# Slot tables written anew in a two-layer cross-attention kernel, with one-hot operations ahead of the eighth slot's maxima and fourteen identity products a group

**Profiler page.** One profiled execution on the slowest core, in us unless ns is written; L12 is line 12 of the kernel. 1 busy time (PEld: TensorE's weight loads), 2 busy tenths in 40 slices (PEclk: granted clock), 3 DMA queues, 4 the chain that ended last, 5 costly groups with the idle time before them and its releaser, 6 DMA issues.

```text
span 243.9 us, 8270 instructions
## 1 busy us (share of the span) xinstructions
PE 204.4 (84%) x3220; PEld 163.3 (67%) x3220; DVE 199.1 (82%) x342; ACT 180.0 (74%) x386; POOL 175.7 (72%) x255
## 2 busy tenths in 40 slices
PE   3713889899879998999799979997999799999673
PEld 1111657677656886698668867786778677889562
DVE  7689765548775999699969998799959997777994
ACT  3442689989977889878977998889867969586511
POOL 6998339248749655997499939994796479687680
PEclk9975699999967999999999999999999999999999
DMA  6499844553464366224733365416111120301003
GB/s 195 116 263 231 197 112 104 167 164 105 122 165 116 90 189 179 61 62 137 197 107 94 98 175 149 113 37 187 47 37 36 20 51 6 111 3 48 0 0 89
DMA packets 32741, 26.68 MB, mean 109 GB/s; under 512 B 3146, under 2 KB 30522, under 8 KB 32702
## 3 DMA queue, kind: packets, MB, share of 16 engines
q1 hardware_dynamic: 31110, 24.82, 37.6%
q10 hardware_dynamic: 1592, 1.32, 2.7%
HBM read 11.09 MB, written 2.12 MB: 54 GB/s over the span
## 4 chain that ended last, share of the span: by engine, by line
PE 33%; DVE 19%; ACT 16%; issue 15%; POOL 11%; DMA 3%; ACTq 2%; POOLq 0%; SPq 0%; DVEq 0%
PE ps_tok L801 5%; ACT probs L1163 5%; DVE negm L1407 4%; PE ps_prep L736 3%; DVE s L1504 3%; PE ps_l L855 3%; PE ps_b L681 2%; PE ps_prep L819 2%; PE ps_a L703 2%; ACT kv L1147 2%; DVE prod L1445 2%; DMA kst<-k 2%; ACTq L1112 2%; PE ps_prep L745 2%; ACT tn L1232 2%
## 5 line engine op out<-in xcount | busy, mean ns | idle before, releaser
L1407 DVE TENSOR_REDUCE negm<-ps_a 128x8 f32<-128x1024 f32 x60 | 73.0, 1217 | 13.2 <-PE ps_a L703 13.2
L1163 ACT ACTIVATE probs<-ps_b 128x1024 f32<-128x1024 f32 x64 | 65.0, 1015 | 8.0 <-PE ps_b L681 7.0
L703 PE MATMUL ps_a<-kst,qst 62*128 62x128 bf16 x480 | 24.9, 225 | 11.8 <-DMA kst<-k 7.3
L681 PE MATMUL ps_b<-qst,kst 64*128 64x128 bf16 x512 | 25.8, 221 | 3.3 <-ACT probs L1163 2.0
L703 PEld LDWEIGHTS ps_a<-kst,qst 62*128 62x128 bf16 x480 | 16.5, 98 | 15.0 <-issue 10.0
L855 PE MATMUL ps_l<-kv,onehot 128*128 128x128 bf16 x288 | 21.4, 219 | 4.6 <-DVE vpad L1434 2.1
L855 PEld LDWEIGHTS ps_l<-kv,onehot 128*128 128x128 bf16 x288 | 17.3, 98 | 8.1 <-issue 3.3
L681 PEld LDWEIGHTS ps_b<-qst,kst 64*128 64x128 bf16 x512 | 15.0, 95 | 11.0 <-issue 2.7
L566 POOL TENSOR_TENSOR o<-prod 128x256 f32<-128x256 f32 x14 | 10.8, 770 | 11.3 <-DVE prod L1445 11.3
L515 POOL TENSOR_TENSOR kvf<-kvf,kv 128x512 f32<-128x512 f32 x16 | 18.2, 1159 | 0.9 <-ACT kvf L1148 0.9
L519 POOL TENSOR_TENSOR kv<-kvf,kv 128x512 bf16<-128x512 f32 x16 | 18.5, 1162 | 0.2 <-ACT kv L1154 0.2
(11 more groups left out here) (204 smaller groups left out, 571.1 us busy)
## 6 DMA issues: line engine op xcount, KB each, us to landing
qst<-q SPq DMA_DIRECT2D x48, 128.0 KB, 2.4
kst<-k SPq DMA_DIRECT2D x38, 128.0 KB
xT<-in_xT_dram SPq DMA_DIRECT2D x8, 256.0 KB, 3.5
cT<-in_ctxT_dram SPq DMA_DIRECT2D x8, 256.0 KB, 3.5
cg<-in_ctx_dram SPq DMA_DIRECT2D x8, 256.0 KB, 4.2
xres<-in_x_dram SPq DMA_DIRECT2D x8, 256.0 KB, 4.5
out_dram<-outg SPq DMA_DIRECT2D x7, 256.0 KB, 2.8
kst<-k ACTq DMA_DIRECT2D x10, 128.0 KB
```

The costliest lines, as they stand in the source:

```text
L681: last = nc.tensor.matmul(ps_b[:, 512 * e + (t % 4) * P:512 * e + (t % 4 + 1) * P], kst[p][rows, t, at:at + S], qst[p][rows, t, at:at + S] ...
L703: last = nc.tensor.matmul(bank[:, 512 * e + (t % 4) * P:512 * e + (t % 4 + 1) * P], qst[p][rows, t, at:at + S], kst[p][rows, t, at:at + S] ...
L1163: act.activation(probs[b % 3][:, 1024 * c:1024 * (c + 1)], ps_b[:, :], ACT.Exp, scale=SCALE).then_inc(exp_ok, 1)
L1407: nc.vector.tensor_reduce(negm[j % 2][:, b % 2, :, 4 * c:4 * c + 4], max_bank(i)[:, :].rearrange("p (e t k) -> p e t k", e=2, t=4), AX.X, ...
```

**Old kernel.**

| what | before |
|---|---|
| median of 3 runs | 246.38 us (245.97 to 246.97) |
| the profiled execution, its time and its span | 245.66 us, span 243.9 us |
| TensorE products busy | 204.4 us, 84% |
| VectorE busy | 199.1 us, 82% |
| ScalarE busy | 180.0 us, 74% |
| GpSimd busy | 175.7 us, 72% |
| maxima of the scores, VectorE, 60 | 73.0 us, 1217 ns each |
| exponentials, ScalarE, 64 | 65.0 us, 1015 ns each |
| chain that ended last | TensorE 33%, VectorE 19%, ScalarE 16%, issue 15%, GpSimd 11% |

**Task.**

```python
# layer 0
attn = einsum('bhqd,bhkd->bhqk', qh, kh) / sqrt(8)
attn = where(mask[:, None, None, :] == 0, -1e9, attn)
out = einsum('bhqk,bhkd->bhqd', softmax(attn, -1), vh)   # then heads side by side
x = out @ Wo.T + bo + q
x = (x - mean(x)) / sqrt(var(x) + 1e-05) * ln_gamma + ln_beta
# layer 1
q = split(rmsnorm(x, gamma_q) @ Wq.T)
kn = rmsnorm(ctx, gamma_kv)
k, v = split(kn @ Wk.T), split(kn @ Wv.T)
w = where(abs(ctx_pos - idx[:, :, None]) <= 1, square(relu(q @ k / sqrt(8))), 0)
out = (w / maximum(w.sum(-1), 1e-6)) @ v
return x + out @ Wo.T
```

**Patch.** The tables of slots of four engines are written anew: calls change their place inside a slot or move to a neighbouring one. No operation of the computation is added or taken away. On VectorE the products with v, the one-hot comparisons and the maxima of slots 6 and 7 change places; on TensorE a selection and the projections do, and eight identity products come between the scores of slot 0 and six behind the projection of q1 in slot 7. `keep_busy` now waits for the attention output of the group it is called with. The code behind the loop stays.

```diff
@@ -595,9 +595,9 @@
                         residual_k(G + 2)
                     if is_group(G):
                         low_kv(G, 0)
-                elif u == 3:
                     if 0 <= G < NG - 2:
                         low_q(G + 2)
+                elif u == 3:
                     if n == 3:
                         residual_kv(0, 1)
                     if G >= 1 and is_group(G):
@@ -622,11 +622,11 @@
                 elif u == 6:
                     if is_group(G - 2):
                         sum_v(2 * (G - 2))
+                    if is_group(G - 1):
+                        affine(G - 1)
                 elif u == 7:
                     if is_group(G - 2):
                         sum_v(2 * (G - 2) + 1)
-                    if is_group(G - 1):
-                        affine(G - 1)
                     if 0 <= 2 * G + 3 < NP:
                         max_terms(2 * G + 3)
                     if is_group(G - 1) and G - 1 < K:
@@ -891,8 +891,8 @@
                 pe.wait_ge(on_ok, 2 * g + 5)
                 turn_o1(g)
 
-            def keep_busy(times):
-                pe.wait_ge(on_ok, 1)
+            def keep_busy(g, times):
+                pe.wait_ge(on_ok, 2 * g + 1)
                 for _ in range(times):
                     nc.tensor.matmul(ps_s[:, 0:P], identb[:, :], identb[:, :], start=True, stop=True)
 
@@ -912,6 +912,8 @@
                     if n == FIRST:
                         first_masks(0)
                     scores_kq(n)
+                    if is_group(G - 1) and is_group(G):
+                        keep_busy(G - 1, 8)
                     scores_qk(n + 2 * LEAD)
                     if n == FIRST:
                         project_q(0, -1)
@@ -924,8 +926,10 @@
                 elif u == 1:
                     if 0 <= 2 * G + 1 < NP:
                         max_rows(2 * G + 1)
+                    scores_qk(n + 2 * LEAD)
                     scores_kq(n)
-                    scores_qk(n + 2 * LEAD)
+                    if n == 1:
+                        project_kv(0, 1)
                     if n == FIRST + 1:
                         project_k(0)
                         first_masks(1)
@@ -937,14 +941,12 @@
                         to_tokens(2 * (G - 1) + 1)
                     if is_group(G - 2):
                         select_k(GROUP * (G - 2))
+                        select_k(GROUP * (G - 2) + 1)
                     if n == 1:
-                        project_kv(0, 1)
                         project_c0()
                 elif u == 2:
                     scores_kq(n)
                     scores_qk(n + 2 * LEAD)
-                    if is_group(G - 2):
-                        select_k(GROUP * (G - 2) + 1)
                     if 0 <= G < NG - 1:
                         project_v(G + 1, G)
                     if is_group(G - 1):
@@ -977,30 +979,33 @@
                 elif u == 6:
                     if is_group(G - 2):
                         select_v(GROUP * (G - 2) + 1)
+                    scores_kq(n)
+                    if n == FIRST + 6:
+                        project_q(1, -1)
                     scores_qk(n + 2 * LEAD)
-                    scores_kq(n)
+                    if is_group(G - 2):
+                        select_v(GROUP * (G - 2) + 2)
                     if is_group(G - 1):
                         turn_tn(G - 1)
                     if is_group(G - 2):
-                        select_v(GROUP * (G - 2) + 2)
                         select_v(GROUP * (G - 2) + 3)
                     if n == -2:
                         project_v(0, -1)
                     if n == 6:
-                        keep_busy(16)
-                    if n == FIRST + 6:
-                        project_q(1, -1)
+                        keep_busy(0, 16)
                 elif u == 7:
                     scores_kq(n)
-                    scores_qk(n + 2 * LEAD)
                     if n == FIRST + 7:
                         project_k(1)
-                    if is_group(G - 1):
-                        project_q1(G - 1)
+                    scores_qk(n + 2 * LEAD)
                     if n == -1:
                         project_kv(0, 0)
                     if n == 7:
-                        keep_busy(32)
+                        keep_busy(0, 32)
+                    if is_group(G - 1):
+                        project_q1(G - 1)
+                        if G < NG:
+                            keep_busy(G, 6)
 
             for n in range(FIRST, END):
                 step(n)
@@ -1263,7 +1268,6 @@
                         high_k(1)
                     if 0 <= G < NG - 2:
                         high_q(G + 2)
-                        middle_q(G + 2)
                     if is_group(G - 1):
                         copy_pv(2 * G - 1)
                     if is_group(G - 3):
@@ -1271,18 +1275,20 @@
                     if 0 <= 2 * G + 1 < NP:
                         copy_max_rows(2 * G + 1)
                 elif u == 1:
-                    exps(n)
                     if n == FIRST + 1:
                         middle_q(0)
                     if n == FIRST + 9:
                         middle_k(1)
+                    if 0 <= G < NG - 2:
+                        middle_q(G + 2)
+                    exps(n)
                 elif u == 2:
                     if n == FIRST + 2:
                         high_k(0)
+                    if is_group(G):
+                        middle_kv(G, 0)
                     if n == -6:
                         scale_weights()
-                    if is_group(G):
-                        middle_kv(G, 0)
                     if 0 <= G < NG - 2:
                         high_k(G + 2)
                     exps(n)
@@ -1298,10 +1304,11 @@
                     exps(n)
                     if n == FIRST + 3:
                         middle_k(0)
+                    if 1 <= G < NG - 1:
+                        copy_kv(G + 1, 0, (0,))
                     if 0 <= G < NG - 2:
                         middle_k(G + 2)
                     if 1 <= G < NG - 1:
-                        copy_kv(G + 1, 0, (0,))
                         copy_kv(G + 1, 0, (1,))
                 elif u == 4:
                     exps(n)
@@ -1324,26 +1331,26 @@
                     if is_group(G - 1):
                         layer_norm(G - 1)
                 elif u == 6:
-                    exps(n)
-                    if G == 0:
-                        copy_kv(1, 1)
                     if n == FIRST + 6:
                         spread_masks(1)
                         high_q(1)
+                    exps(n)
+                    if is_group(G - 1):
+                        copy_x1T(G - 1)
+                    if G == 0:
+                        copy_kv(1, 1)
                     if -1 <= G < NG - 2:
                         square(G + 2, range(0, 2))
-                    if is_group(G - 1):
-                        copy_x1T(G - 1)
                     if n == -2:
                         copy_v(0)
                 elif u == 7:
                     exps(n)
+                    if n == FIRST + 7:
+                        middle_q(1)
                     if is_group(G - 1):
                         copy_q1(G - 1)
                     if -1 <= G < NG - 2:
                         square(G + 2, range(2, 4))
-                    if n == FIRST + 7:
-                        middle_q(1)
                     if n == -1:
                         copy_kv(0, 0)
 
@@ -1589,6 +1596,7 @@
                     maxima(n + 2 * LEAD)
                     if n == FIRST + 1:
                         keys(0)
+                        low_q(0)
                     if n == FIRST + 9:
                         low_k(1)
                     if 0 <= G < NG - 2:
@@ -1600,8 +1608,6 @@
                     if is_group(G - 2):
                         product_k(GROUP * (G - 2))
                         product_k(GROUP * (G - 2) + 1)
-                    if n == FIRST + 1:
-                        low_q(0)
                 elif u == 2:
                     if n == FIRST + 2:
                         residual_k(0)
@@ -1622,40 +1628,42 @@
                         layer0(G - 1)
                     if is_group(G - 2):
                         square_scores1(G - 2)
+                    if is_group(G - 1):
+                        moments(G - 1)
                 elif u == 4:
                     maxima(n + 2 * LEAD)
                     if is_group(G - 1):
-                        moments(G - 1)
                         aggregate(G - 1)
+                    if is_group(G - 2):
+                        reciprocal1(G - 2)
                 elif u == 5:
                     maxima(n + 2 * LEAD)
                     if n == -3:
                         clip_positions()
-                    if is_group(G - 2):
-                        reciprocal1(G - 2)
                     if is_group(G):
                         normalise(2 * G)
                 elif u == 6:
+                    if is_group(G - 2):
```

(23 more changed lines are left out.)

**Effect.** The kernel now needs 1.5% more time.

The changed kernel takes 249.74 us (median of 5 runs, 249.05 to 250.74) against 245.97 us for the kernel before (median of 5, 245.61 to 246.97). The ratio is 1.015, 95% interval 1.0114 to 1.0186: it is slower, by 3.8 us.

A forecast was written before the change was run, and what follows sets the result against it. No engine alone was taken as the limit of the 25.53 us group, with TensorE at about 24.6 us capping gains; 0.3 us a group over six groups gave 246.4 - 1.8 = 244.6 us, range 241.6 to 248.0.

The forecast's parts named there:

- 0.3 us a group: Whole steady group: the counted net gain from the new tables, over six groups 1.8 us, from 246.4 to 244.6 us.
- mostly fill idle time: Fourteen identity products a group on TensorE: about 0.8 us, mostly in idle time, lifting TensorE to about 24.6 us a group.
- The strongest way to the other side: Identity products delay scores feeding VectorE at slots 7 and 0: 0.4 us in each of six groups, 248.8 us; slower: 0.20.
- The four local gains: TensorE's 0.92 us wait filled; GpSimd's wait about 1 us shorter; ScalarE's 0.28 us wait gone; slot 1 scores 0.23 us sooner.
- The conversion of q that moved ahead of an exponential: On ScalarE: it leaves an idle place for a full one, delaying an exponential by some 0.6 us, which later waits absorb.
- has nothing to win there: Granted clock in the steady groups: already granted in full, so no gain was counted from it.

**Why the prediction was wrong.**

The prediction was 244.6 us, range 241.6 to 248.0, by a gain of 0.3 us a group. Measured were 249.74 us and a loss of 0.53 us a group.

**The main cause.** The change puts two one-hot operations of VectorE next to each other and brings GpSimd's layer norm scale and shift, 1.3 us each, to the same moment. A one-hot that meets a GpSimd operation ends only 0.15 us behind it, so the pair took 1.99 us where one alone takes 0.34. TensorE stood 0.56 us for the maxima behind the pair, and a group went from 25.53 to 26.06 us. The runs show that VectorE held the group: without the identity products TensorE stood 1.12 us there and the group stayed at 26.03 us. With all three one-hots also moved to where GpSimd is idle, VectorE needed 0.87 us for them, the group was 25.46 us and the kernel took 244.25 us, 0.9935 of the kernel before. The Trainium skill, Advanced Engine Details and Errata, Mode Summary, says that VectorE's second port to SBUF is shared with GpSimd and that instructions of VectorE that use two ports and those of GpSimd block each other. The trace agrees for these one-hots (bf16, one tensor read, SBUF to SBUF), by the ends 0.15 us behind GpSimd's; that it is this port, no run here shows.

**A second limit close behind.** With the three one-hots moved and the identity products kept, the group stayed at 26.11 us. The one-hots then stood ahead of the first product with v, for which TensorE waited 1.15 us in place of 0.37. From there to the scores of slot 0 TensorE had no gap, and 0.89 us of this chain were identity products. In the changed kernel itself this limit lay lower, by the 0.56 us for which TensorE waited behind the last identity product.

**The sum "0.3 us a group", the step that failed.** It was made of gains only. VectorE's 22.90 us a group were taken over without a price for the one-hots in their new places, although the one-hots are what the change moves on VectorE. They were 4.8 us longer over the kernel, 16.9 in place of 12.1 us, while VectorE's whole busy time grew by 4.6 us.

**Identity products "mostly fill idle time".** Right for the groups of the kernel as changed: taking them out left a group at 26.03 us and brought no time, 250.67 us, ratio 1.0201, against 1.015 with them. Their size was about right too: 0.8 us forecast, and without them TensorE was busy 0.93 us less a group. But it was right only because VectorE was later still. With the three one-hots ahead of the products with v they cost the whole difference, 26.11 against 25.46 us a group. The strongest way to the other side that the prediction named, identity products ahead of scores at a cost of 0.4 us a group, gave 248.8 us; it named the second limit and not the first.

**The four local gains.** All were seen: a selection in the place of the 0.92 us wait, GpSimd's wait down from 2.16 to 1.21 us, ScalarE's 0.28 us gone and x1 turned about 0.6 us sooner, counted from the projection of q ahead of it (0.4 was forecast), and scores for the maxima 0.23 us ahead. The conversion of q that moved ahead of an exponential was absorbed, as said: ScalarE still waited 1.20 us for the next scores, at 133.18 us. But these gains didn't add up to a shorter group. The stretch of TensorE from the scores of slot 0 to the end of the fourth selection took 11.18 us before (123.94 to 135.12) and 11.19 after (124.70 to 135.89). TensorE has no gap in it, so that scores that come first there only let others come last. The rest of the group, where VectorE is without a gap, grew from 14.36 to 14.87 us: about 1.1 us more for the first two one-hots, less 0.5 us for a product with v that now stands behind the scores, and other small changes.

**The clock "has nothing to win there".** It had something to lose. In the last group of the loop the late maxima left TensorE 1.46 us without work, the granted clock fell from 1.00 to 0.58 over the next 2 us, close to the lower level, and the values took 3.61 us in place of 1.95. With 24 identity products in this gap alone the values were back at 1.95 us and the kernel at 248.82 us, 1.0114 of the kernel before. The Trainium skill, TensorE: Matmul & The Clock Gate, Part 1, says that the throttled clock is the default and that activity lifts it; the run with the gap filled agrees. But a gap did not bring the fall each time: without the fourteen identity products a group TensorE stood 1.81 us at the same place and the values took 1.95 us.

**The sum as measured**, by the starts of the projection of q in the profiled executions: the changed kernel was 1.25 us behind at 52.55 us, 0.19 at 98.98, 1.28 at 151.09, then 2.90 at the last values of the loop (202.28) and 4.5 at the end. The recovery between 52 and 99 us goes with a fall of the clock that of these two only the kernel before had there (granted 0.50 from 70 to 76 us). It can't be credited to the change: the kernel with 24 more products at its end has the same code up to there, and in its profiled execution the clock fell as well (0.53 and 0.61 from 70 to 74 us). The two groups from 98.98 to 151.09 us gave 1.1, the last two of the loop 1.6, and the slow values 1.6. In those last two the values also wait 0.33 and 0.42 us for the last product with v, which now stands behind the maxima of slot 7. What the first 1.25 us are stays open, and most of it can be chance: the two kernels with the same code reached that point at 52.55 and 51.67 us, and one with the old tables of VectorE and TensorE at 52.22.

**What to carry to other kernels.**

Look up where each short operation of VectorE lies against the operations of GpSimd, and price it by the operation that it may meet: two short ones beside a long one cost the long one. When an edit that removes a visible wait brings nothing, look in the chain of waits for a second limit of nearly the same length, also for one that the edit itself has put there, and take both away together before the theory is dropped. Orders of two engines that feed each other belong together: half of them undone took 252.74 us, more than with both old or both new.

**What was not expected of the hardware.**

A one-hot of 512 bf16 elements took 0.34 us with GpSimd idle and up to 1.40 us in the steady groups beside it, and its end lay 0.15 us behind the end of the GpSimd operation in each of these cases: behind L568 at 122.52 and 124.05 us in the kernel before, L576 at 122.81 us in the changed one, and L579 at 153.02 us in the one with the pair moved ahead. Two in a row beside GpSimd operations without a pause fared differently: the first (0.71 us) got through between L568 and L576, the second (1.36 us) had to wait for the end of L576. Where the one-hot was first, it kept its 0.34 us, and the GpSimd operation that began in it, L566, took 0.77 us in place of 0.73 (from 149.64 us on, with VectorE's slots 6 and 7 put back). The maxima, which read PSUM, didn't do so: 1.21 us from 119.83 us on, beside L566 and L568, and from 123.35 us on, beside L579.

A single gap of 1.46 us, with TensorE busy 0.40 us between 200 and 202 us, came right ahead of a granted clock of 0.58 and 0.57 from 202 to 206 us, in a kernel whose TensorE was 95% busy in the groups before. Without the fourteen identity products a gap of 1.81 us at the same place was followed by full clock, and one of 1.14 us a group earlier by a granted clock of 0.50 from 178 to 180 us. So the length of the gap alone doesn't tell where the clock falls, and what does stays open.
